# The attention output projection as seven quadrant products in place of eight, with new orders at two stage borders

## The diff under test

The contraction of `xo` is cut in two, its output features and tokens too, so that weights A and activations B have four quadrants each. Eight products of quadrants become seven (list `XO`): A12·B21, A11·B11, S2·T2, S3·T3, A22·T4, S1·T1, S4·B22. A unit is now one output chunk of one product, 8 x 3 = 24 matmuls on one token half; 28 units make 672 matmuls. Products accumulate in the PSUM banks of earlier ones, and DVE adds a bank to a quadrant of `XT` after every unit (`read`). The sums of weights S2 = A21 + A22 - A11, S3 = A11 - A21, S1 = A21 + A22 and S4 = A12 - S2 are made by POOL (20 operations), from quadrants that SP loads again; of the forms of the activations T3 = B22 - B12, T2 = T3 + B11, T4 = B21 - T2 and T1 = B12 - B11, each in four pieces, POOL makes the differences (20 operations) and DVE the sums and the low parts (40), ACT the high parts. The statistics are taken in 16 groups, of one chunk and token half each (`xo_stat`). The first token half is summed in the last two products and normed there (`norm_pair`). `dk`'s first two units follow in a new order (`xo_dk_pe`), and the product of head 2 stands ahead of the first `gram_pe`. The orders at the end of `do` are changed too. `UNIT0` and the counts of later stages are shifted by the 12 further units (not shown).

```diff
...
-            first_low()
             variance(0)
             inverse(0)
-            added()
+            first_low()
             e.wait_ge(bc_mm, 4 * z - 2 + 2)
             pair(0, 0)
+            added()
+            pair(0, 2)
             second_low()
             variance(1)
-            pair(0, 2)
+            pair(0, 4)
             inverse(1)
-            pair(0, 4)
             pair(0, 6)
...
+            e.wait_ge(w_rdy, UNIT0[name] + 1)
+            part(0, 0, range(2))
             last_stats(e, z, 1)
+            part(0, 0, range(2, 4))
             e.wait_ge(w_rdy, UNIT0[name] + 2)
...
+            part(0, 1, range(4))
+            spread_mean(e, z, 1)
+            for k in range(4, 6):
+                for u in range(2):
+                    part(0, u, [k])
+            spread_inverse(e, z, 1)
+            for k in range(6, KC):
+                for u in range(2):
+                    part(0, u, [k])
+            e.wait_ge(acc_rd, acc_done(before, KC - 1))
+            for k in range(KC):
+                for u in range(2):
+                    part(1, u, [k])
...
+        XOU = UNIT0["xo"]
+        XO = [("A12", "B21"), ("A11", "B11"), ("S2", "T2"), ("S3", "T3"), ("A22", "T4"), ("S1", "T1"), ("S4", "B22")]
+        XO_OUT = [(0, 0), (0, 0), (0, 1), (1, 1), (1, 0), (1, 1), (0, 1)]
...
+        SK = [f32(kb, TOK) for kb in (96, 100, 136, 140)]
+        RA = [f32(120, TOK), f32(124, TOK)]
+        RB = [f32(128, TOK), f32(132, TOK)]
...
+            def rows_for_s2(M):
+                if M > 1:
+                    e.wait_ge(s_add, 2 * (M - 2) + 2)
+                tile_load(SK[M], "A21", M, ra_ld[M % 2])
+                tile_load(RA[M % 2], "A22", M, ra_ld[M % 2])
+                tile_load(RB[M % 2], "A11", M, rb_ld[M % 2])
...
+            wst_load(2)
+            wst_load(3)
+            e.wait_ge(cl_mm, 32)
+            e.dma_start(XT, io["xT"]).then_inc(xr_ld, 16)
+            wst_load(4)
+            wst_load(5)
+            rows_for_s2(0)
+            rows_for_s2(1)
+            wst_load(6)
...
+        def xo_pe(e):
+            for n in range(28):
+                p, M = n // 4, n % 4
+                name = XO[p][1]
+                dst = bank(4 + M) if p == 0 else bank(M)
+                e.wait_ge(w_rdy, XOU + n + 1)
+                if n == 2:
+                    e.wait_ge(cl_lo, 33)
+                if p > 1:
+                    e.wait_ge(acc_rd, 3 + n - 4)
+                for k in range(8):
+                    if M == 0 and k % 2 == 0 and name[0] == "T":
+                        e.wait_ge(qr_lo, FL0 + LOW_OF[name](k // 2))
+                    for a, (w, x) in enumerate(((whi, 0), (whi, 1), (wlo, 0))):
+                        mm = e.matmul(dst, w[:, n % 2, k * P:(k + 1) * P], XB[name][x][:, k, :],
+                                      start=(p in (0, 1, 5) and k == 0 and a == 0), stop=(k == 7 and a == 2),
+                                      skip_group_check=p in (2, 3, 4, 6))
+                mm.then_inc(w_used, 1)
+                if n == 8:
+                    e.wait_ge(ones_ld, 32)
+                if 8 <= n < 12:
+                    xo_stat(e, n - 8)
+                elif n >= 18:
+                    xo_stat(e, n - 14)
+                if n == 22:
+                    xo_mean(e, 0)
+                elif n == 23:
+                    xo_inverse(e, 0)
+            xo_stat(e, 14)
...
+        def xo_dk_pe(e):
...
+            e.wait_ge(w_rdy, UNIT0["dk"] + 1)
+            e.wait_ge(acc_rd, 3 + 24)
+            part(0, 0, range(3))
+            xo_stat(e, 15)
+            part(0, 0, range(3, 6))
+            xo_mean(e, 1)
+            part(0, 0, range(6, 8))
+            e.wait_ge(w_rdy, UNIT0["dk"] + 2)
+            part(0, 1, range(4))
+            xo_inverse(e, 1)
+            part(0, 1, range(4, 8))
...
+            def lo(n):
+                e.wait_ge(w_hi, XOU + n + 1)
+                e.scalar_tensor_tensor(out=wlo[:, n % 2, :], in0=xo_source(n), scalar=W_SCALE, in1=whi[:, n % 2, :],
+                                       op0=ALU.mult, op1=ALU.subtract).then_inc(w_rdy, 1)
+            def both(j):
+                e.wait_ge(y_sum, FD0 + 2 * j + 2)
+                e.tensor_tensor(fa[j % 2], fa[j % 2], fb, ALU.add).then_inc(xc_h, 1)
+            def plus_b11(j):
+                e.wait_ge(qr_hi, FH0 + 2 * j + 1)
+                e.tensor_tensor(fa[j % 2], fa[j % 2], xpair("B11", 0, j), ALU.add).then_inc(xc_h, 1)
+                e.wait_ge(xc_h, FS0 + 3 * j + 2)
+                e.tensor_tensor(fa[j % 2], fa[j % 2], xpair("B11", 1, j), ALU.add).then_inc(xc_h, 1)
+            def low(name, j):
+                sums, his = {"T3": (3 * j + 1, 2 * j + 1), "T2": (3 * j + 3, 2 * j + 2), "T4": (14 + 2 * j, 9 + j),
+                             "T1": (21 + j, 13 + j)}[name]
+                e.wait_ge(xc_h, FS0 + sums)
+                e.wait_ge(qr_hi, FH0 + his)
+                e.tensor_tensor(xpair(name, 1, j), fa[j % 2], xpair(name, 0, j), ALU.subtract).then_inc(qr_lo, 1)
+            def t4_sums(j):
+                e.wait_ge(y_sum, FD0 + 8 + j + 1)
+                e.tensor_tensor(fa[j % 2], fa[j % 2], xpair("B21", 1, j), ALU.add).then_inc(xc_h, 1)
+                e.wait_ge(xc_h, FS0 + 12 + 2 * j + 1)
+                e.wait_ge(qr_lo, FL0 + 2 * j + 2)
+                e.tensor_tensor(fa[j % 2], fa[j % 2], xpair("T2", 1, j), ALU.subtract).then_inc(xc_h, 1)
+            def t1_sum(j):
+                e.wait_ge(y_sum, FD0 + 12 + 2 * j + 2)
+                e.tensor_tensor(fa[j % 2], fa[j % 2], fb, ALU.add).then_inc(xc_h, 1)
+            def read(n):
+                p, M = n // 4, n % 4
+                row, half = XO_OUT[p]
+                e.wait_ge(w_used, XOU + n + 1)
+                if p in (1, 5, 6):
+                    e.wait_ge(acc_rd, 3 + {1: n - 4, 5: n - 8, 6: n - 16}[p])
+                x = token_half(XT[:, M + 4 * row, :], half)
+                e.scalar_tensor_tensor(out=x, in0=bank(4 + M if p == 0 else M), scalar=1.0 / W_SCALE, in1=x,
+                                       op0=ALU.mult, op1=ALU.add).then_inc(acc_rd, 1)
...
+            both(0)
+            lo(2)
+            low("T3", 0)
+            plus_b11(0)
+            both(1)
+            lo(3)
+            low("T2", 0)
+            low("T3", 1)
+            plus_b11(1)
+            lo(4)
+            low("T2", 1)
+            both(2)
+            lo(5)
+            e.wait_ge(xr_ld, 16)
+            read(0)
...
+            for n in range(8, 27):
+                lo(n + 1)
+                read(n - 1)
+                if n in (11, 12, 13, 14):
+                    low("T4", n - 11)
+                if n in (10, 11, 12, 13):
+                    t4_sums(n - 10)
+                if n in (16, 17, 18, 19):
+                    low("T1", n - 16)
+                if n in (15, 16, 17, 18):
+                    t1_sum(n - 15)
+                if n == 22:
+                    variance(0)
+                elif n == 23:
+                    inverse(0)
+                elif n > 23:
+                    norm_pair(0, 2 * (n - 24))
+            split_lo(e, UNIT0["dk"], 0)
+            read(26)
+            norm_pair(0, 6)
+            read(27)
+            split_lo(e, UNIT0["dk"] + 1, 1)
+            variance(1)
+            inverse(1)
+            for c in range(0, KC, 2):
+                norm_pair(1, c)
...
+            def two(j, base, one_, other):
+                e.tensor_tensor(fa[j % 2], xpair(one_, 0, j), xpair(other, 0, j), ALU.subtract).then_inc(y_sum, 1)
+                if j:
+                    e.wait_ge(xc_h, FS0 + base(j - 1))
+                e.tensor_tensor(fb, xpair(one_, 1, j), xpair(other, 1, j), ALU.subtract).then_inc(y_sum, 1)
...
+            def t4(j):
+                e.wait_ge(qr_hi, FH0 + 2 * j + 2)
+                e.wait_ge(qr_lo, FL0 + (2 * (j + 2) + 2 if j < 2 else 8 + (j - 2) + 1))
+                e.tensor_tensor(fa[j % 2], xpair("B21", 0, j), xpair("T2", 0, j), ALU.subtract).then_inc(y_sum, 1)
...
+            def s2(M):
+                e.wait_ge(ra_ld[M % 2], 32 * (M // 2 + 1))
+                e.tensor_tensor(SK[M], SK[M], RA[M % 2], ALU.add).then_inc(s_add, 1)
+                e.wait_ge(rb_ld[M % 2], 16 * (M // 2 + 1))
+                e.wait_ge(s_add, 2 * M + 1)
+                e.tensor_tensor(SK[M], SK[M], RB[M % 2], ALU.subtract).then_inc(s_add, 1)
...
+            def s1(M):
+                n = 20 + M
+                e.wait_ge(w_ld[n % 2], 16 * (8 + XO_WST.index(n) // 2 + 1))
+                e.wait_ge(rb_ld[M % 2], 64 + 16 * (M // 2 + 1))
+                e.tensor_tensor(wst[:, n % 2, :], wst[:, n % 2, :], RB[M % 2], ALU.add).then_inc(s_add, 1)
...
+            e.wait_ge(cl_lo, 33)
+            t3(0)
+            t3(1)
+            ln_pick(e, 1)
+            e.wait_ge(pk, 10)
+            t3(2)
+            s2(0)
+            t3(3)
+            s2(1)
+            s2(2)
+            s2(3)
+            s3(0)
+            s3(1)
+            t4(0)
...
+            t1(0)
```

(55 more changed lines are left out.)

374 lines of the change are left out of this document (307 added, 67 removed).

## The computation

```python
    # in _L0_xattn_ref: 16 heads of 128
        ctx = ctx_lat.transpose(0, 2, 1, 3).reshape(Bv, Sv, H * K)
        return ctx @ Wo.T
...
    x = x + _L0_xattn_ref(_layernorm(x, axis=-1), ctx_512, ...)
    x = x + _L0_attn_ref(_layernorm(x, axis=-1), ...)
    x = x + _L0_ffn_ref(_layernorm(x, axis=-1), ...)
```

## Baseline

| | |
|---|---|
| median of three runs | 2523.39 us |
| the profiled execution's own time | 2521.99 us |
| its span, first to last instruction | 2520.2 us |
| mean granted TensorE clock | 0.985 |
| TensorE busy | 2429.9 us (96%) |
| DVE, ACT, POOL busy | 1534.9, 1033.7, 856.6 us |
| stage `xo`, its first to its last matmul | 907.91 to 1088.40 us |

### Its profile

One profiled execution on the slowest core, in us unless ns is written; L12 is line 12 of the kernel. 1 busy time (PEld: TensorE's weight loads), 2 busy tenths in 40 slices (PEclk: granted clock), 3 DMA queues, 4 the chain that ended last, 5 costly groups with the idle time before them and its releaser, 6 DMA issues.

```text
span 2520.2 us, 39523 instructions
## 1 busy us (share of the span) xinstructions
PE 2429.9 (96%) x15153; PEld 1169.5 (46%) x15153; DVE 1534.9 (61%) x1905; ACT 1033.7 (41%) x1399; POOL 856.6 (34%) x483
## 2 busy tenths in 40 slices
PE   7999998799999989989999999999999999999999
PEld 3333333355555544445554444555444444444444
DVE  6666668677777721167766666776116446666654
ACT  4222212566666621144444554664114333443422
POOL 5777777576676500030007605553003000000000
PEclk9999999799999999989999999999999999999999
DMA  4111112455555441111113113665112202222721
GB/s 146 36 53 37 52 61 78 121 112 119 121 110 119 96 131 51 50 34 49 47 47 62 50 42 78 127 124 115 51 50 109 84 26 72 82 82 101 259 84 59
DMA packets 293645, 209.57 MB, mean 83 GB/s; under 512 B 241840, under 2 KB 260272, under 8 KB 293296
## 3 DMA queue, kind: packets, MB, share of 16 engines
q1 hardware_dynamic: 275568, 204.91, 29.4%
q0 software_dynamic: 1088, 2.16, 0.6%
...
## 4 chain that ended last, share of the span: by engine, by line
PE 77%; POOL 8%; issue 7%; DVE 5%; ACT 2%; DMA 1%; SPq 0%; ACTq 0%; POOLq 0%; DVEq 0%
PE ps L177 36%; PE ps L2054 17%; PE ps L1086 6%; PE ps L1071 6%; POOL arena L868 6%; PE ps L1471 3%; PE ps L386 3%; PE ps L1055 2%; PE ps L1101 2%; POOL wlo L163 1%; DVE arena L822 1%; POOL arena L861 1%; DVE arena L1460 1%; PE ps L294 1%; DVE wlo L167 1%
## 5 line engine op out<-in xcount | busy, mean ns | idle before, releaser
L177 PE MATMUL ps<-arena,whi 128*128 128x512 f16 x3328 | 859.8, 381 | 15.4 <-issue 5.5
L177 PEld LDWEIGHTS ps<-arena,whi 128*128 128x128 f16 x3328 | 318.4, 98 | 431.6 <-issue 54.1
L177 PE MATMUL ps<-arena,wlo 128*128 128x512 f16 x1664 | 496.5, 380 | 0.0
L2054 PE MATMUL ps<-arena,whi 128*128 128x512 f16 x1344 | 399.7, 379 | 0.0
L822 DVE TENSOR_TENSOR arena<-ps,arena 128x1024 f32<-128x1024 f32 x192 | 221.3, 1216 | 85.4 <-PE ps L748 85.3
L868 POOL TENSOR_TENSOR arena<-arena 128x1024 f32<-128x1024 f32 x96 | 226.1, 2377 | 109.5 <-DVE arena L822 109.4
L177 PEld LDWEIGHTS ps<-arena,wlo 128*128 128x128 f16 x1664 | 163.4, 98 | 198.1 <-issue 3.2
L2054 PE MATMUL ps<-arena,wlo 128*128 128x512 f16 x672 | 254.7, 379 | 0.0
L2054 PEld LDWEIGHTS ps<-arena,whi 128*128 128x128 f16 x1344 | 131.5, 98 | 158.5
L167 DVE SCALAR_TENSOR_TENSOR wlo<-wst,whi 128x1024 f16<-128x1024 f32 x64 | 81.6, 1277 | 200.2 <-ACT whi L136 200.2
L1071 PE MATMUL ps<-arena 128*128 128x512 f16 x768 | 185.1, 385 | 2.7 <-DVE arena L973 2.6
...
## 6 DMA issues: line engine op xcount, KB each, us to landing
wst<-wstream SPq DMA_DIRECT2D x112, 512.0 KB, 3.3
...
```

Source lines behind the costliest of these rows:

```text
L177: mm = e.matmul(dst[:, c * HALF:(c + 1) * HALF], w, x[:, k0 + k, c * HALF:(c + 1) * HALF], start=(first and k == ks[0] and a == 0), stop=( ...
L2054: mm = e.matmul(bank(p), w[:, s, k * P:(k + 1) * P], forms[name][x][:, k, :], start=(k == 0 and a == 0), stop=(k == 7 and a == 2))
```

## Expected

The prediction took `xo` to be bound by the number of TensorE's matmuls. Its terms summed to +17.9 on the profiled 2521.99 us, giving 2539.9 and a median of 2541.3, range 2531 to 2550.

## Measured

Change in run time: +0.88%.

The changed kernel takes 2544.71 us (median of four runs, 2542.76 to 2546.24) against 2523.14 for the kernel before, measured beside it: ratio 1.0088, 95% interval 1.0075 to 1.0100. The prediction said 2541.3. The profiled execution took 2544.1 (span 2542.3), 22.1 more than that of before; the sum was +17.9.

What follows compares the result with a forecast made beforehand.

Steps and rivals of the forecast that it cites:

- the sum: Whole kernel: all predicted savings and costs added, +17.9 us on the profiled execution.
- Matmuls and statistics: In `xo`: 768 matmuls become 672, -20.8 us; 16 half statistics groups replace seven whole and two half, +6.8.
- the terms without exclusion: Rival for `xo`: DVE and POOL run side by side, so the kernel gets faster, -25.9 us or 2497.5; chance 0.16.
- Entry: Start of `xo`: the wait for the columns of ones and the slow clock behind it go, -7.3 us.
- Exclusion: In `xo`: DVE and POOL operations on SBUF hold each other, adding 1.09 and 2.21 us each; until unit 8, +31.4.
- After unit 8: In `xo`, to the split of unit 19: DVE's and POOL's times add up beyond TensorE's, +16.2 us; nothing added later.
- The rival of the falling clock: In `xo`: slow stretches follow ten or more waits, +6 to +13 us, or 2547 to 2555; chance 0.12.
- Borders: Ends of `xo` and `do`: waits for splits and, in `xo`, the slow matmuls behind shrink, -4.0 and -2.9 us.
- I leave 1.7 of 4.6: End of `do`: first split moves ahead, two chunks of differences still follow the last matmul, so -2.9 us.
- `dk`: the term: Start of `dk`: a product moves ahead of the first `gram_pe`, but the second needs head 1's keys, -1.5 us.

Runs made afterwards that it cites:

- POOL's work made short: Changed kernel with POOL's twenty weight sums and twenty activation differences run on 8 columns, waits and loads kept, results wrong: 2496.42 us, ratio 0.9901.
- the ones alone: Kernel before, with TensorE waiting for the columns of ones ahead of the first statistics, not the projection's first matmul: 2516.32 us, ratio 0.9977.
- opening half of the loop: Changed kernel with ACT's high parts and DVE's low parts of T4 and T1 one unit later in their queues: 2542.40 us, ratio 1.0076.

## Afterwards

### Why the prediction was right, point by point

- **Matmuls and statistics: right.** 96 records fewer; unit 8's statistics and the next three occupy 1.0 each. With POOL's work made short, the kernel came to 2496.42, where the terms without exclusion gave 2497.5.
- **Entry: right in size and cause.** No idle time stands at the stage's start, and the ones alone are worth 6.3 of the 7.3; the last 1.4 us is the wait for the last values, which units 0 and 1 do without.
- **Exclusion: shown.** Its steps, 1.09 and 2.21, recur in the changed kernel (1.08 and 2.20); taking POOL's work away gives 48.3 us back, where the prediction had 43.8. Until unit 8 the queue of DVE is full, as reckoned, and the delay was 28.9 for 31.4.
- **After unit 8 the size was right up to unit 19, and the way to it was not.** Up to the split of unit 19 the delay was 15.9 us for 16.2 (78.3 from unit 8, against 62.4 for eleven units and five groups of statistics; the prediction counted four). The split of unit 20, where I added nothing, cost 5.4 more. I added up the busy times of both engines, but DVE was busy for 60 of 90 us. What the timeline shows is the loop through ACT's queue, 7.4 us by itself with two sums in it, which POOL's operations lengthen. By itself it costs little: with POOL's work made short, unit 8 to unit 20 took 5.3 us more than TensorE needs (74.0 for 68.7), in the changed kernel 21.3. How the 16.0 between them are shared between late differences, held operations and the loop isn't settled: opening half of the loop gave 4.3 by the trace.
- **The clock.** The rival of the falling clock was partly there: in `xo` the granted clock is 0.85, 0.92 and 0.96 in the three windows, and TensorE's busy time is 178.1 us against 163.1 with POOL's work made short. As I read the timeline, most of these 15 us are no loss of their own, since the next wait after a slow stretch again ends with a DVE split, whenever TensorE came to it. Behind the last wait there is no such cover: the last window takes 53.2 us, 2 more than with POOL's work made short.
- **Borders.** At the end of `xo` no wait is left; from the last product's end to `beta` the changed kernel takes 25.4 (1117.62 to 1143.05) and the one before 29.8 (1086.33 to 1116.09), 4.3 less for 4.0. At `do` I expected 2.9 and 1.1 came back: "I leave 1.7 of 4.6" was too little, since four waits, three for low parts of the normed chunks (2.8) and one for the second split (0.9), follow the first matmuls. They are no shorter than the 3.36 before; what came back is the slow stretch, for two matmuls behind them take 0.6 and not 1.03.
- **`dk`: the term was mis-sized**, +0.4 for -1.5. The 2.5 us for the third tap are there, but the second `gram_pe` then waits 6.1 for head 1's keys, and a few heads on the gain is gone. No run changed that order alone.
- **Not foreseen:** -4.2 in `dq` and `dv`. It recurs: the matmuls from the 7000th to the 3000th before the end take 643.1 to 645.6 us in the four traces with the old order of the first heads' products, and 638.7 to 641.9 in the ten with the new one. TensorE's waits for line 1691 (now 2215) fall from 9.4 to 7.5 us, and there are fewer slow stretches. Which part of the change brings it wasn't tried.
- **The sum: in part luck.** +17.9 was forecast, +22.1 measured. The errors, -2.5 until unit 8, +5.4 at unit 20, +1.8 at `do`, +1.9 in `dk`, -4.2 in `dq` and `dv` and 2.0 of slow clock at the end of `xo`, partly cancel.
